# An adaLN block with attention and experts: the out projections issued ahead of the values

**Trace summary.** How to read it: one execution, slowest core, us unless ns; L and a number is a source line. 1 busy time by engine, 2 the same in 40 slices (tenths; PEclk the granted TensorE clock), 3 DMA queues, 4 the chain that set the end, 5 groups by cost and what they waited for, 6 DMA issues and landing times.

```text
span 1822.1 us, 36127 instructions
## 1 busy us (share of the span) xinstructions
PE 1727.3 (95%) x10356; PEld 1284.5 (70%) x10356; DVE 1262.3 (69%) x4923; ACT 1026.5 (56%) x3227; POOL 328.0 (18%) x483
## 2 busy tenths in 40 slices
PE   6899999999999999999979999999999999999998
PEld 4677777777777777777756666666666666666665
DVE  4566666766766766666667767777777777777764
ACT  4888888888888888888843333233333233333232
POOL 4432322322332322323210000000000000000000
PEclk8999999999999999999989999999999999999999
DMA  8100000000000000000000000000000000000000
GB/s 203 51 7 3 6 6 3 6 5 4 6 3 6 6 3 6 6 3 3 2 1 1 6 7 7 7 0 6 6 6 6 6 1 6 6 6 6 6 1 12
DMA packets 26058, 19.98 MB, mean 11 GB/s; under 512 B 6752, under 2 KB 23296, under 8 KB 25984
## 3 DMA queue, kind: packets, MB, share of 16 engines
q1 hardware_dynamic: 25984, 19.20, 4.0%
HBM read 14.97 MB, written 4.23 MB: 11 GB/s over the span
## 4 chain that ended last, share of the span: by engine, by line
PE 58%; ACT 21%; issue 12%; DVE 7%; POOL 1%; DMA 0%; DVEq 0%; SPq 0%; ACTq 0%; POOLq 0%
PE bank L514 16%; ACT s_sb L1097 12%; PE bank L325 12%; PE bank L327 11%; PE bank L326 11%; PE bank L508 4%; ACT qk_sb L1088 4%; DVE s_sb L1211 3%; ACT qk_sb L1087 3%; ACT zT_hi L1109 2%; PE bank L949 2%; DVE v_sb L1193 1%; DVE bnst L1163 1%; DVE smin L1211 1%; DMA stage<-in_L_attn_W_o_dram 0%
## 5 line engine op out<-in xcount | busy, mean ns | idle before, releaser
L1097 ACT ACTIVATE s_sb<-s_sb,smin 128x256 f32<-128x256 f32 (+1 forms) x1024 | 453.2, 451 | 141.9 <-DVE smin L1211 141.9
L562 ACT ACTIVATE act_sb<-bank 128x512 f32<-128x512 f32 x336 | 200.5, 597 | 547.4 <-PE bank L327 547.3
L325 PE MATMUL bank<-hT_hi,wgu_hi 128*128 128x512 f32 x672 | 380.0, 565 | 5.1 <-DVE x_all L1218 5.1
L594 DVE TENSOR_TENSOR prod_sb<-bank,act_sb 128x512 f32<-128x512 f32 x336 | 231.3, 688 | 170.4 <-PE bank L327 124.1
L514 PE MATMUL bank<-hid,wd 128*128 128x512 f32 x672 | 342.9, 592 | 0.0
L1211 DVE CUSTOM_DVE_ANT_0 s_sb<-bank,causal 128x256 f32<-128x256 f32 (+1 forms) x1024 | 297.3, 353 | 22.6 <-issue 19.7
L327 PE MATMUL bank<-hT_hi,wgu_lo 128*128 128x512 f32 x672 | 267.5, 398 | 0.0
L326 PE MATMUL bank<-hT_lo,wgu_hi 128*128 128x512 f32 x672 | 265.2, 395 | 0.0
L816 POOL TENSOR_TENSOR vn<-v_sb,rz 128x256 f32<-128x256 f32 x256 | 156.7, 613 | 524.1 <-DVE rz L1202 524.1
L604 DVE TENSOR_TENSOR hid<-bank,prod_sb 128x512 f32<-128x512 f32 x320 | 220.0, 687 | 44.3 <-PE bank L514 34.3
L964 PE MATMUL bank<-s_sb,vn 128*64 128x256 f32 (+1 forms) x2048 | 203.2, 337 | 12.3 <-POOL vn L816 9.8
(11 more groups left out here) (164 smaller groups left out, 2638.2 us busy)
## 6 DMA issues: line engine op xcount, KB each, us to landing
mod_bc<-mod_rows SPq DMA_DIRECT2D x32, 128.0 KB, 2.9
out_dram<-x_all SPq DMA_DIRECT2D x16, 256.0 KB, 2.3
stage<-in_L_attn_W_qkv_dram SPq DMA_DIRECT2D x1, 1536.0 KB, 7.8
stage<-in_L_attn_W_o_dram SPq DMA_DIRECT2D x1, 512.0 KB, 8.8
s_sb<-in_L_wmod_dram SPq DMA_DIRECT2D x1, 384.0 KB, 3.0
x_all<-in_L_attn_x_dram SPq DMA_DIRECT2D x1, 256.0 KB, 3.3
stage<-L_ffn_anchor_w_gate_dram SPq DMA_DIRECT2D x1, 256.0 KB, 7.9
stage<-n_L_ffn_anchor_w_up_dram SPq DMA_DIRECT2D x1, 256.0 KB, 8.4
```

The source lines that it names most:

```text
L325: pe.matmul(dst, lhs_hi, rhs_hi, start=start, stop=False)
L562: act.activation(act_sb[:, q], pG[q][:], ACT.Silu).then_inc(silu_done, 1)
L594: dve.tensor_tensor(prod_sb[:, q], pU[q][:], act_sb[:, q], ALU.mult).then_inc(au_done, 1)
L1097: ins = act.activation(s_sb[:, n, cols], s_sb[:, n, cols], ACT.Exp, bias=smin[:, n, k:k + 1], scale=-1.0, accum_out=zsum[:, j % 4, k, h:h ...
```

**Timings so far.**

| what | value |
|---|---|
| time, median of 3 | 1823.42 us (1822.69 to 1827.49) |
| the profiled execution: its own time / span | 1823.81 us / 1822.1 us |
| TensorE, VectorE, ScalarE, GpSimd busy over the span | 95%, 69%, 56%, 18% |
| 100 to 900 us (attention): TensorE, VectorE, ScalarE busy | 751.29, 544.70, 667.96 us of 800 |
| 960 to 1822 us (experts): TensorE busy | 857.44 us of 862 |
| granted clock of TensorE, 100 to 900 us | 1.00 |
| one sequence, scores of the fourth step to the next fourth step | 503.39 to 530.72 us |
| one out projection, first matmul to the scores after it | 516.72 to 517.51 us |

**Task.**

```python
h = _layernorm(x) * (1 + ca) + sa
normed = h * rsqrt(mean(h * h) + EPS)
qkv = normed @ W_qkv.T + b_qkv                 # 16 heads of 64
scores = einsum('bqhd,bkhd->bhqk', q, k)
scores = where(causal_mask, -inf, scores)
attn = softmax(scores, axis=-2)                # over the queries
z = einsum('bhqk,bkhd->bqhd', attn, v)
x = x + ga * (z @ W_o.T + b_o)
h = _layernorm(x) * (1 + cb) + sb
x = x + gb * _L0_ffn_ref(h, ...)               # 32 routed experts, top 6; shared; anchors
```

**Patch.** The same out projections, with the same waits of their own, are issued directly behind the two projections of each step, ahead of the value projections or transposes, in place of the end of the step. In the last sequence's last step, which has no projections, they come ahead of the router's logits.

```diff
+            def out_before(q, u, b):
+                if u:
+                    project_out(pe, q - 1, u - 1, b)
+                elif not is_first(b):
+                    project_out(pe, q - 1, QUADS - 1, b - 1)
+
@@ u == 0
                         project(pe, 3, par, 1)
+                        out_before(q, u, b)
                         pe.wait_ge(qk_done, g0 + 3)
                         values(pe, b, par, 2, 0)
@@ u == 3, not the last sequence
                         project(pe, 1, 1 - par, 1)
+                        out_before(q, u, b)
                         pe.wait_ge(qk_done, g0 + 9)
                         values(pe, b + 1, 1 - par, 0, 0)
                         pe.wait_ge(qk_done, g0 + 10)
                         values(pe, b + 1, 1 - par, 1, 1)
                     else:
+                        out_before(q, u, b)
                         logits(pe, 0, 0)
-
-                    if u:
-                        project_out(pe, q - 1, u - 1, b)
-                    elif not is_first(b):
-                        project_out(pe, q - 1, QUADS - 1, b - 1)
```

**After the run.** About level: a run takes 0.34% more time than it did.

The changed kernel takes 1828.99 us (median of 6 runs, 1828.71 to 1830.25); the kernel before, on the same chip, 1822.24 us (6 runs). The ratio is 1.0034, 95% interval 1.0021 to 1.0047: slower by 6.75 us. The profiled execution has a span of 1828.1 us against 1822.1 us. From 100 to 900 us, which is most of the attention, the granted clock of TensorE is 1.00 in both.

The account below looks back on a forecast made before the run. The prediction took attention to be paced by a ring of TensorE, VectorE and ScalarE; +0.7 +0.05 -0.45 = +0.3 us per sequence, about +9 us over 31 sequences, gave 1832 us, range 1815 to 1843.

Parts of the forecast that it names:

- +0.7 us from the fourth step: Fourth step: out projection fills no gap, pushes values back about 0.7 us; the whole delay reaches the exponentials through VectorE's chain.
- +0.05 from the first: First step: values late too, but VectorE would wait for ScalarE anyhow; loss of about 0.05 us per sequence.
- nothing from the third: Third step: ScalarE's chain sets the pace, so the moved out projection changes nothing.
- -0.45 from the second: Second step: out projection fills about 0.5 us of TensorE's two waits; mask and exponentials come only some 0.45 us sooner.
- slower by over 0.3%: Whole kernel: outcome given chance 0.62, against 0.20 for within 0.3% and 0.18 for faster by over 0.3%.
- The strongest counter-case: Fourth step: VectorE's chain absorbs the delay, second step's gain stands alone, 1809 us; faster by over 0.3% had chance 0.18.
- The rival: First step: TensorE's wait for GpSimd's scaled values makes the loss; raised after the measurement, no size or chance in the prediction.

**Why the prediction was right.**

**The main cause.** A sequence is worked off in four steps. In the fourth step of a sequence the out projection can't start before VectorE has made the low part of z, which is as late as the wait that the values had there anyway. It fills no idle time and pushes the values back by the length of an out projection, 0.8 us; VectorE, which then idled 1.86 us for them instead of 1.15, gets them 0.7 us later. VectorE takes the values rows in its queue ahead of the statistics, the reciprocal and the mask of the next step, and ScalarE was already idle 1.71 us for that mask: all of the delay arrives, 7.25 to 7.93 us between the exponentials. The out projection moved in the fourth step alone made the kernel slower by 21.0 us (1822.5 to 1843.5 us). With the move made everywhere but VectorE's statistics taken from the end of the fourth step to the third, the kernel took 1802.65 us, and 1816.79 us with the statistics moved but TensorE's order as before: without that chain the same reordering is a gain of 14.1 us.

**The sum, point by point.** Forecast per sequence: +0.7 us from the fourth step, +0.05 from the first, nothing from the third, -0.45 from the second; together +0.3 us, 9 us over 31 sequences, 1832 us. Measured between the exponentials: +0.68 (+0.71 in every second sequence), +0.01, 0.00, -0.51; two sequences take 55.44 us instead of 55.08, so +0.18 us each. Signs and places were right. The sum was +0.18 instead of +0.3 for two reasons: the second step's gain was taken too small, and the 0.05 us of the first step didn't come. For the second step the forecast took -0.45 us because it had VectorE's values rows ahead of the mask, but the rows ended in time, the mask came 1.00 us after the scores as before, and the scores came 0.55 us sooner (6.65 us after those of the second step instead of 7.20); the gain was 0.51 us.

**Behind the steady state.** 0.18 us x 31 would be 5.6 us. By the exponentials of the profiled executions, 2.1 us are lost by the first step of the third sequence (99.86 to 101.98 us), 5.4 us more in the 28 sequences behind it (to 876.92 and 884.42 us in the next to last sequence, which is +7.5 in all), and 1.5 us come back at the end (the span is 6.0 us longer); what brings them back is open. The 2.1 us come with TensorE's clock, not with the waits. Just ahead of them the changed kernel is 0.9 us in front (89.53 against 90.44 us). Then one step takes 12.45 us instead of 9.42: from 92 to 98 us the granted clock is 0.50 in the changed kernel, which is 1.2 GHz, and 1.00 in the kernel before, which is 2.4 GHz. With the out projection early in the fourth step alone, the same order of TensorE in this step, the clock stayed at 1.00 and the step took 9.68 us, so the low clock costs about 2.8 us there. Ahead of the fall TensorE was busy for 3.41 of the 5 us from 80 to 85 us and 0.03 of the 2 us from 90 to 92 us; the kernel before had 4.13 and 0.49. The kernel with the second step's out projection alone early had 3.42 and 0.38 and kept 1.00, so why the clock fell stays open.

**What of the 6.75 us is luck.** The times of one kernel go with the mean granted clock of the run: the kernel before took 1820.86 to 1821.08 us at 0.994, 1821.35 to 1822.56 at 0.993 and 1823.51 to 1825.35 at 0.992. The changed kernel's six runs are at 0.991 and 0.992. At the same mean clock the difference is therefore about 5 us, an estimate (1828.99 less 1823.7, the median of the four runs of the kernel before at 0.992), and that is what the steady state gives. The forecast of 9 us had no term for the clock; part of its nearness to 6.75 us is luck. Whether the change is slower by over 0.3%, which the forecast held most likely, isn't settled: the interval runs from 0.21 to 0.47%.

**The strongest counter-case** was that VectorE would absorb the delay of the fourth step, since the next scores come sooner too, and that 1809 us would be left. The kernels in which that delay doesn't exist come to about this time: 1808.16 us with the out projection early in the second step alone, 1812.12 us early in all steps but the fourth (1808.17 us in the one of its four runs with a mean clock of 0.993). In the changed kernel the first step's scores are hardly late (7.67 us after those of the fourth step, 7.60 before), but their mask stands behind the statistics: the exponentials of the fourth step's second pair end at 515.37 us, and the reciprocal made from them runs at 516.89 us.

This last pair of numbers bears out a sentence of the Trainium skill, "PSUM — Partial Sum Buffer", section "Engine vs sequencer instructions": "ScalarE/VectorE/GpSimdE queues are strict FIFO." An instruction with its input ready for 1.5 us still waits behind late ones.

**The rival** was the wait for GpSimd's scaled values, up to 0.69 us in the first step and new in its size (13.4 us in all for the matmuls). It costs nothing that shows: the interval between the exponentials behind it is 6.44 us before and 6.45 after, and in the kernel with the early out projection in the fourth step alone, which has it too (13.1 us), it is 6.44 us.

**What to carry to other kernels.**

Before a matmul group is moved into an idle stretch of TensorE, compare when its own input is ready with what ends the idle time: in the second step it filled two waits and gave 0.5 us, in the fourth its input came with the end of the wait and it only delayed its neighbour by 0.7 us. Ask then who reads the neighbour, and what stands behind that read in the reader's queue; here 0.92 us of statistics that the mask doesn't need stood between the late values and the mask. The Trainium skill, "Perfetto Trace Analysis", section "Optimization Strategies", advises to optimize the engines that block the critical path when the matmul engine waits for them; these runs agree, since moving VectorE's statistics gave 5.7 us in the old order of TensorE and 26.3 us (1828.99 to 1802.65) in the new one.

**What wasn't expected of the hardware.**

The idle 0.38 us on VectorE that the profile puts down to issue (13 times between 100 and 900 us, once in two sequences) goes with a longer path in every second sequence (7.66 instead of 7.25 us). When the 0.92 us of VectorE's statistics were moved elsewhere in the kernel before, the two kinds of sequence were alike (7.12 and 7.11 us).

The second thing is the clock. Between 92 and 98 us, in the second sequence, TensorE's granted clock was 0.50 in the changed kernel and 1.00 in the kernel before. In one step that was worth about 2.8 us, as much as 16 sequences of the steady difference (0.18 us each). So a difference of 6.75 us in 1822 is only read rightly with the granted clock of each stretch beside it, the first 100 us too.
